# Last value products moved into the next head, and near units of two quarters with one pass for sum and maximum

## The chip, the cores and the metric

The kernel runs on one core of a Trainium2 chip. The metric is the device time of one execution in microseconds, from the first to the last instruction with what the launch puts around them. Five engines work side by side and meet only through semaphores: TensorE (PE in the rows; PEld is its weight load), VectorE (DVE), ScalarE (ACT), GpSimd (POOL) and SyncE (SP), which here issues most transfers.

## What is computed

One transformer block on 2048 tokens of 128 features: a modulated attention with 16 heads of 8 features and relative positions, then a routed feed-forward part. The change touches only the attention:

```python
scores = einsum('bhqd,bhkd->bhqk', Q, K) * scale
rel_pos = clip(rel + 64, 0, 127); p2c_pos = clip(-rel + 64, 0, 127)
c2p = take_along_axis(einsum('bhqd,shd->bhqs', Q, pos_key) * scale, rel_pos, -1)
p2c = take_along_axis(einsum('bhkd,shd->bhks', K, pos_query) * scale, p2c_pos, -1)
probs = softmax(scores + c2p + swapaxes(p2c), axis=-1)
ctx = einsum('bhqk,bhkd->bhqd', probs, V)
```

Positions further apart than 64 all take the same end value of the tables, so only blocks near the diagonal need the gathered position terms; everywhere else the clipped value goes into a few extra rows of the matmul operands.

## The kernel before, in words

Queries and keys are cut into 16 tiles of 128. One head goes through two passes. Pass a (`unit_a` on TensorE) computes the scores to find each query's maximum. Pass b (`scores_b`, then `values_b`) computes them again, transposed, with the maximum already taken off, lets ScalarE take the exponential (L861) and multiplies the result by the values. Pass a of head ha runs among pass b of the head before it, hb = ha - 1: `merged` writes out one order by hand, in 17 steps, and TensorE and ScalarE both walk it. Step 0 holds seven units of pass a and nothing of pass b; each later step holds some five units (a near unit counts for two) and two halves of a key tile's scores. `LATER` fixes the order of the units: two near, four far, two near, four far, two strips, four far, two near, four far, two near, four far, two strips, four far, then far units and the next head's position tables.

A unit fills one bank of `at_ring`, which has three, in turn; TensorE waits in `free_ring` until the bank's last user is done. Far units are up to 448 keys of one query tile; VectorE takes their maximum straight out of the bank (L919). The 8 near units are one quarter (64 keys) of the 256 keys around the diagonal for eight query tiles: 64-column products (L736) and, summed into the same bank, transposed blocks of the gathered key term `p_win` (L741). VectorE adds the gathered query term `c_win` and writes the sum to `win` in SBUF (L911), waits for its own semaphore, and then takes a maximum for each tile out of `win` (L916). The 4 strips are the 64 keys on either side; ScalarE copies them to `win` (L874), VectorE takes their maxima (L916).

At the end of a head VectorE takes the row maximum over all units (L923), TensorE turns it (L762, the third bank), and VectorE splits it into three bf16 parts (L929 to L938, semaphore `m_split`). SP and ScalarE send the parts as extra rows of the pass-b operand (L525); GpSimd subtracts the maximum from the near blocks, 16 tiles in turn (L646).

Value products of key tile j (L816, eight matmul rows of 512 columns) follow the scores of tile j + 1. Those of tiles 14 and 15 stand at the very end of the head's turn, behind the turn of the row maximum and ahead of the next head's first near unit. Then VectorE, behind its splits, waits for the last value product (semaphore `pv`) and copies `at_ctx` out (L944), ahead of the next head's first near unit in its own queue. SP sends the copy to memory (L622) at the end of its own turn.

## Time and profile before

| | us |
|---|---|
| median of three runs | 1823.97 (1823.64 to 1825.15) |
| the profiled execution, whole | 1822.57 |
| its span, first to last instruction | 1820.8 |
| one head in the steady part (row maximum to row maximum, 495.35 to 563.62) | 68.27 |

The profiled execution is 1.4 us below the median, and 1.8 us of it lie outside the span. The page gives a busy share for each engine over the whole span and a strip of 40 slices; the views called windows, timeline and transfers come from the same execution. In the windows view each engine has its busy time and, in brackets, its instructions. PEclk is the granted TensorE clock, where 1.00 is 2.4 GHz and 0.50 is 1.2 GHz.

### The profile page before, as it was taken

The page shows a single profiled execution, that of the slowest core. Times are in us where ns is not written, and L with a number is a line of the kernel's source. Part 1 is how long each engine was busy: PE and PEld are TensorE (multiplying, and loading weights), DVE is VectorE, ACT ScalarE, POOL GpSimd, SP SyncE. Part 2 cuts the span into 40 slices and gives each one's busy share as a digit, 9 for nine tenths or more (in the row PEclk, how much of TensorE's full clock was granted, in tenths as well). Part 3 has the DMA queues.
Part 4 walks back from the last instruction along what each step waited for, and adds up shares of the span by engine and source line. Part 5 has one row for each costly group of instructions (what it writes and reads, how often), then busy time and mean ns, then how long its engine had stood idle before and what let it go on. Part 6 is the DMA issues. An engine that isn't in the chain of part 4 may idle for free. (4 is left out here: it accounts for less than half of the span.)

```text
span 1820.8 us, 31236 instructions
## 1 busy us (share of the span) xinstructions
PE 1441.0 (79%) x10665; PEld 757.8 (42%) x10665; DVE 1293.9 (71%) x3592; ACT 1029.0 (57%) x1940; POOL 535.8 (29%) x625
## 2 busy tenths in 40 slices
PE   5465898998998998898898898873566665589996
PEld 3232343343343343343343343222345454467885
DVE  6475777777777777777777777606788998558784
ACT  1111654654654654654654654560487887639996
POOL 2405144244244244244244244132222222101111
PEclk9555988988988988988988988986677877899998
DMA  7798857757758757757757756000789999425443
GB/s 140 219 213 217 214 136 180 192 132 180 194 132 180 194 134 178 194 132 180 193 133 179 194 133 155 3 23 21 319 342 357 367 370 354 185 96 195 180 171 147
DMA packets 182662, 339.48 MB, mean 186 GB/s; under 512 B 20594, under 2 KB 159218, under 8 KB 174338
## 3 DMA queue, kind: packets, MB, share of 16 engines
q1 hardware_dynamic: 171778, 198.62, 43.8%
q0 software_dynamic: 9216, 138.94, 19.6%
q8 instruction: 78, 1.28, 0.3%
q14 instruction: 54, 0.44, 0.1%
q10 hardware_dynamic: 1536, 0.20, 0.1%
HBM read 257.04 MB, written 80.27 MB: 185 GB/s over the span
## 5 line engine op out<-in xcount | busy, mean ns | idle before, releaser
L861 ACT ACTIVATE at_prob<-at_scores 128x1024 f32<-128x1024 f32 x512 | 517.8, 1025 | 450.7 <-PE at_scores L787 449.4
L919 DVE TENSOR_REDUCE at_mx<-at_ring 128x1 f32<-128x416 f32 (+1 forms) x989 | 524.3, 586 | 209.5 <-PE at_ring L757 207.7
L646 POOL TENSOR_SCALAR at_win<-at_win,at_mrow 128x384 f32<-128x384 f32 x256 | 312.8, 1250 | 230.2 <-DVE at_mrow L923 230.2
L816 PE MATMUL at_ctx<-at_prob,at_vh 128*32 128x512 f32 x2048 | 292.9, 647 | 2.2 <-ACT at_prob L861 0.3
L1305 ACT ACTIVATE le_q_prod<-le_q_rows,le_q_hid 128x128 f32<-128x128 f32 x768 | 228.4, 387 | 90.4 <-DVE le_q_hid L1278 89.2
L1274 DVE CUSTOM_DVE_ANT_0 le_q_prod<-le_q_rows,le_q_token 128x128 f32<-128x128 f32 x768 | 214.4, 346 | 17.6 <-DMA le_q_rows<-in_v_leaves,le_q_index 7.3
L1369 PE MATMUL le_q_ps<-ident,le_q_prod 128*128 128x128 f32 x768 | 132.9, 346 | 115.5 <-ACT le_q_prod L1305 115.1
L653 POOL COPY at_ext<-at_ext 128x512 f32<-128x512 f32 x128 | 76.9, 616 | 492.6 <-ACT at_ext L847 492.6
L757 PE MATMUL at_ring<-at_ra,at_qa 57*128 57x416 bf16 (+7 forms) x586 | 178.3, 364 | 40.9 <-DVE at_mx L919 23.8
L757 PE MATMUL at_ring<-at_la,at_qa 57*128 57x416 bf16 (+9 forms) x587 | 153.9, 325 | 34.5 <-DVE at_mx L919 22.6
L1369 PEld LDWEIGHTS le_q_ps<-ident,le_q_prod 128*128 128x128 f32 x768 | 117.9, 181 | 132.9 <-ACT le_q_prod L1305 132.9
L793 PE MATMUL at_scores<-ident,at_win 128*128 128x128 f32 x736 | 156.9, 317 | 0.9 <-ACT at_prob L861 0.8
L787 PE MATMUL at_scores<-at_qb,at_lb 60*128 60x512 bf16 (+3 forms) x512 | 152.5, 412 | 4.6 <-DMA at_qb<-at_mpart 4.6
L916 DVE TENSOR_REDUCE at_mx<-at_win 128x7 f32<-128x448 f32 (+1 forms) x192 | 124.7, 664 | 29.4 <-ACT at_win L874 25.0
L787 PE MATMUL at_scores<-at_qb,at_rb 60*128 60x512 bf16 (+3 forms) x512 | 132.3, 346 | 0.0
L911 DVE TENSOR_TENSOR at_win<-at_ring,at_c_win 128x512 f32<-128x512 f32 (+1 forms) x125 | 83.9, 671 | 50.8 <-PE at_ring L741 48.0
L757 PEld LDWEIGHTS at_ring<-at_ra,at_qa 57*128 57x128 bf16 x586 | 50.6, 98 | 160.8 <-DVE at_mx L919 105.6
L757 PEld LDWEIGHTS at_ring<-at_la,at_qa 57*128 57x128 bf16 x587 | 41.4, 94 | 180.4 <-DVE at_mx L919 125.1
L793 PEld LDWEIGHTS at_scores<-ident,at_win 128*128 128x128 f32 x736 | 84.6, 152 | 58.4 <-issue 34.3
L741 PE MATMUL at_ring<-ident,at_p_win 64*128 64x64 f32 x968 | 103.7, 273 | 0.0
L741 PEld LDWEIGHTS at_ring<-ident,at_p_win 64*128 64x128 f32 x968 | 92.1, 181 | 0.0
L1630 ACT ACTIVATE mi_prod<-mi_rows,mi_hid 128x128 f32<-128x128 f32 x256 | 78.2, 389 | 0.5
(234 smaller groups left out, 1837.6 us busy)
## 6 DMA issues: line engine op xcount, KB each, us to landing
skew_scratch<-at_ext SPq DMA_DIRECT2D x128, 512.0 KB, 7.2
at_c_win<-skew_scratch SPq DMA_DIRECT2D x64, 512.0 KB, 8.8
at_p_win<-skew_scratch SPq DMA_DIRECT2D x128, 256.0 KB, 8.7
at_la<-k_left_stack SPq DMA_DIRECT2D x32, 240.0 KB
at_lb<-k_left_stack SPq DMA_DIRECT2D x32, 240.0 KB
at_qa<-q_stack SPq DMA_DIRECT2D x32, 228.0 KB
at_qb<-q_stack SPq DMA_DIRECT2D x32, 228.0 KB
at_ra<-k_left_stack SPq DMA_DIRECT2D x32, 192.0 KB
```

The costliest lines, as they stand in the source:

```text
L646: nc.gpsimd.tensor_scalar(near, near, mrow[:, pb, i:i + 1], None, ALU.subtract).then_inc(win_less, 1)
L741: last = nc.tensor.matmul(v[:, i - first, :], p_win[keys, j, c:c + P], ident[keys, keys], is_transpose=True, start=False, stop=True, skip_ ...
L757: last = nc.tensor.matmul(out[:, col:col + width], qa[rows, pa, P * i:P * (i + 1)], (la if is_left else ra)[rows, pa, k:k + width], start= ...
L787: return nc.tensor.matmul(scores[:, half, b, o:o + P * (e - i)], (lb if i > j else rb)[rows, pb, P * j:P * (j + 1)], qb[rows, pb, P * i:P ...
L793: return nc.tensor.matmul(scores[:, half, b, o:o + P], win[:, pb, i, off:off + P], ident[:], is_transpose=True, start=True, stop=True, ski ...
L816: last = nc.tensor.matmul(ctx_ps[32 * g:32 * (g + 1), :], vh[:, pb, j, :], prob[:, (2 * j + half) % 4, b * BANK:(b + 1) * BANK], start=(j ...
L861: nc.scalar.activation(prob[:, n % 4, :], scores[:, n % 2, :, :].rearrange("p b q -> p (b q)"), ACT.Exp, scale=SCALE).then_inc(exped, 1)
L916: nc.vector.reduce_max(mx[:, first:end, q + 1], kept, AX.X).then_inc(win_max, 1)
L919: nc.vector.reduce_max(mx[:, i, 6 + u:7 + u], bank(ha, pos)[:, 0:far_units(i)[u][0]], AX.X).then_inc(far_max, 1)
L1274: nc.vector.tensor_tensor_reduce(prod1[:, l, :], row[:, W1 + l * D:W1 + (l + 1) * D], token, 1.0, row[:, B1 + l:B1 + l + 1], ALU.mult, ALU ...
L1305: ins = nc.scalar.mul(prod2[:, s, l, :], rows[:, s, W2 + l * D:W2 + (l + 1) * D], hid[:, s, 2, l:l + 1])
L1369: end = nc.tensor.matmul(o, prod2[:, s, l, :], ident[:], is_transpose=True, start=False, stop=(l == LW - 1))
```

## The change

There are two parts. First, the value products of key tiles 14 and 15 of a head leave the end of that head's turn. They stand in step 0 of the next turn: tile 14 behind the next head's first two near units, tile 15 two far units later. The copy of `at_ctx` moves from VectorE to ScalarE, at the place of tile 15 in the order; SP sends that head's context one turn later. Waits that used the head's last `pv` to protect `win` use its last `score`. Second, a near unit is now four query tiles by two quarters (quarters 0 and 2, or 1 and 3) in place of eight tiles by one. VectorE handles it with four `tensor_tensor_reduce` calls, one for each query tile, 128 elements each (64 at the two ends): the sum goes to `win`, its maximum over both quarters to `mx`. The separate maximum of near units (L916) and the wait on its own semaphore go. TensorE frees a near bank after the fourth call.

```diff
+        def none_late(hb):
+            return hb is None or is_first(hb)
...
+                late = [("late", j) for j in (NT - 2, NT - 1)] if s == 0 and not none_late(hb) else []
...
+                us[2:2] = late[:1]
+                us[5:5] = late[1:]
...
+        def near_unit(w):
+
+            g, side = divmod(w, 2)
+            return g, side, [(i, c, 2 * c + side) for i in range(g * TG, (g + 1) * TG) for c in range(2)
+                             if not (i == 0 and 2 * c + side == 0) and not (i == NT - 1 and 2 * c + side == 3)]
...
-                if hb is not None:
-
+                for hb, pb in ([] if none_late(hb) else [(hb - 1, 1 - pb)]) + ([(hb, pb)] if is_last(hb) else []):
                     sp.wait_ge(ctx_kept, hb + 1)
...
-                    pe.wait_ge(near_kept, ha * N_WIN + n - N_TAB + 1)
+                    pe.wait_ge(near_kept, ha * N_KEPT + (n - N_TAB + 1) * TG)
...
-                    for group in range(max(first * 4 // NT - (q == 0), 0), min((end + (q == 3) + TG - 1) // TG, NT // TG)):
+                    g, side, blocks = near_unit(n - N_TAB)
+                    for group in range(max(g + side - 1, 0), min(g + side + 1, NT // TG)):
                         pe.wait_ge(p_in[group], (ha + 1) * 32)
...
+                    for i, c, q in blocks:
+                        nc.tensor.matmul(v[:, i % TG, c, :], qa[rows, pa, P * i:P * (i + 1)],
                                          la[rows, pa, P * i - SPAN + SPAN * q:P * i + SPAN * q],
+                                         start=((i, c, q) == blocks[0]), stop=False, skip_group_check=True)
+                    for i, c, q in blocks:
+                        j, at = i + (-1, 0, 0, 1)[q], P if q < 2 else 0
+                        last = nc.tensor.matmul(v[:, i % TG, c, :], p_win[keys, j, at:at + P], ident[keys, keys],
                                                 is_transpose=True, start=False, stop=True, skip_group_check=True)
...
+                    elif kind == "late":
+                        values_b(hb - 1, 1 - pb, n)
                     else:
                         scores_b(hb, pb, n)
-                        if n % 2 and n > 1:
+                        if n % 2 and n > 1 and (n < N_B - 1 or is_last(hb)):
                             values_b(hb, pb, n // 2 - 1)
-                if hb is not None:
+                if is_last(hb):
                     values_b(hb, pb, NT - 1)
...
+            def keep_context(hb, pb):
+
+                act.wait_ge(pv, (hb + 1) * NT)
+                if hb > 1:
+
+                    act.wait_ge(ctx_out[pb], (loads_of(hb, pb) - 2) * 8 * NB + 16)
+                nc.scalar.copy(ctx_sb[:, pb, :], ctx_ps[:]).then_inc(ctx_kept, 1)
...
-                            act.wait_ge(pv, (ha - 1) * NT)
+                            act.wait_ge(score, (ha - 1) * N_B)
...
+                            for i in range(g * TG, (g + 1) * TG):
+                                c = slice(int(i == 0 and side == 0), 2 - int(i == NT - 1 and side == 1))
+                                kept = win[:, pa, i, SPAN:SPAN + WIN].rearrange("p (c b k) -> p c b k", b=2, k=SPAN)
+                                added = c_win[:, i, :].rearrange("p (c b k) -> p c b k", b=2, k=SPAN)
+                                nc.vector.tensor_tensor_reduce(
+                                    kept[:, c, side, :], banked[:, i % TG, c, :], added[:, c, side, :], 1.0, -3.0e38,
+                                    ALU.add, ALU.max, mx[:, i, 1 + side:2 + side]).then_inc(near_kept, 1)
...
-                                nc.vector.tensor_tensor(kept, banked, c_win[:, first:end, SPAN * q:SPAN * (q + 1)], ALU.add
-                                                        ).then_inc(near_kept, 1)
-                                dve.wait_ge(near_kept, ha * N_WIN + n - N_TAB + 1)
...
-                if hb is not None:
-                    dve.wait_ge(pv, (hb + 1) * NT)
-                    if not isinstance(hb, int) or hb > 1:
-
-                        dve.wait_ge(ctx_out[pb], (loads_of(hb, pb) - 2) * 8 * NB + 16)
-                    nc.vector.tensor_copy(ctx_sb[:, pb, :], ctx_ps[:]).then_inc(ctx_kept, 1)
```

## Rows read from the trace of the kernel before

**Rows 1.** The page: busy time and share of engines; granted clock in 40 slices.

```profile
PE 1441.0 (79%) x10665; PEld 757.8 (42%) x10665; DVE 1293.9 (71%) x3592; ACT 1029.0 (57%) x1940; POOL 535.8 (29%) x625
...
PEclk9555988988988988988988988986677877899998
```

**Rows 2.** Windows view: fourteen heads together, from one row maximum to another.

```profile
core 0: us, PE busy (x) PEld busy (x) DVE busy (x) ACT busy (x) POOL busy (x), PEclk, DMA share, GB/s
...
224.77:1176.22 951.45, 850.96 (x6982) 349.49 (x6982) 694.96 (x1274) 531.32 (x609) 339.53 (x342) 0.88 0.64 160
```

**Rows 3.** Windows view, columns as in rows 2: two heads, three stretches each.

```profile
224.77:239.99 15.22, 11.88 (x116) 6.21 (x117) 12.46 (x23) 4.11 (x6) 14.70 (x13) 0.77 0.67 126
239.99:255.34 15.35, 14.81 (x152) 6.87 (x151) 12.73 (x22) 8.94 (x11) 5.09 (x5) 0.89 0.39 103
255.34:290.44 35.10, 31.67 (x237) 10.61 (x235) 24.44 (x47) 25.09 (x30) 4.81 (x8) 1.00 0.85 230
495.35:510.69 15.34, 12.17 (x116) 6.34 (x117) 12.47 (x24) 4.12 (x6) 14.82 (x13) 0.74 0.70 140
510.69:528.51 17.82, 17.28 (x152) 8.23 (x151) 12.74 (x22) 9.04 (x11) 4.97 (x5) 0.75 0.35 92
528.51:563.62 35.11, 31.68 (x237) 10.61 (x235) 24.45 (x47) 25.09 (x30) 4.81 (x8) 1.00 0.84 216
```

**Rows 4.** Timeline, VectorE: start, duration (us), line, operation; idle before it in brackets.

```profile
495.35 0.32 DVE L923 TENSOR_REDUCE at_mrow<-at_mx 128x16 f32<-128x160 f32 x1
...
497.84 0.57 DVE L938 CAST at_mpart<-at_mleft 16x128 bf16<-16x128 f32 x1
498.88 0.69 DVE L944 COPY at_ctx_sb<-at_ctx 128x512 f32<-128x512 f32 x1 [0.47 <-PE at_ctx L816]
499.67 0.62 DVE L911 TENSOR_TENSOR at_win<-at_ring,at_c_win 128x448 f32<-128x448 f32 x1
...
500.87 0.68 DVE L911 TENSOR_TENSOR at_win<-at_ring,at_c_win 128x512 f32<-128x512 f32 x1
...
502.19 2.21 DVE L919 TENSOR_REDUCE at_mx<-at_ring 128x1 f32<-128x448 f32 x4
```

**Rows 5.** Timeline, TensorE, the same head change.

```profile
496.55 2.26 PE L816 MATMUL at_ctx<-at_prob,at_vh 128*32 128x512 f32 x16
498.74 0.37 PE L736 MATMUL at_ring<-at_la,at_qa 57*128 57x64 bf16 x7
...
501.61 0.36 PE L757 MATMUL at_ring<-at_ra,at_qa 57*128 57x448 bf16 x1 [0.89 <-DVE at_win L911]
502.86 0.55 PE L757 MATMUL at_ring<-at_ra,at_qa 57*128 57x448 bf16 x1 [0.89 <-DVE at_mx L919]
```

**Rows 6.** Windows view, columns as in rows 2, cut where the granted clock changes.

```profile
499.40:502.82 3.42, 1.62 (x21) 0.77 (x14) 3.25 (x7) 0.00 (x0) 3.42 (x4) 0.97 0.15 30
502.82:519.88 17.06, 16.29 (x125) 8.49 (x125) 12.27 (x21) 6.95 (x8) 12.84 (x12) 0.51 0.66 140
...
233.16:243.40 10.24, 9.50 (x71) 4.42 (x68) 8.00 (x15) 4.90 (x6) 10.24 (x9) 0.51 0.84 157
```

**Rows 7.** Timeline, VectorE, in the later leaves stage: two `tensor_tensor_reduce` calls.

```profile
1320.01 0.34 DVE L1274 CUSTOM_DVE_ANT_0 le_q_prod<-le_q_rows,le_q_token 128x128 f32<-128x128 f32 x1
1320.28 0.07 DVE L1274 DVE_READ_ACCUMULATOR2_ANT le_q_hid<- 128x1 f32 x1
1320.28 0.34 DVE L1274 CUSTOM_DVE_ANT_0 le_q_prod<-le_q_rows,le_q_token 128x128 f32<-128x128 f32 x1
```

**Rows 8.** Groups by line: 128 elements, out of SBUF (L1141), out of PSUM (L1741).

```profile
L1741 DVE SCALAR_TENSOR_TENSOR mi_y<-mi_mixed,mi_den,xf 128x128 f32<-128x128 f32 x16 | 5.6, 350 | 29.0 <-PE mi_mixed L1539 29.0
...
L1141 DVE SCALAR_TENSOR_TENSOR no_h<-x_nat,no_mv,no_mod 128x128 f32<-128x128 f32 x16 | 4.3, 347 | 0.0
```

**Rows 9.** Timeline, ScalarE: the first exponential of the next head.

```profile
507.40 1.02 ACT L861 ACTIVATE at_prob<-at_scores 128x1024 f32<-128x1024 f32 x1 [9.71 <-PE at_scores L787]
```

**Rows 10.** Transfers by line: queue, issues, KB, median us from issue to landing.

```profile
at_qb<-at_mpart SPq DMA_DIRECT2D x48, 4.0 KB, 2.0
```

More of the change, by code:

```diff
@@ L74 @@
 N_STRIP = 4
+N_KEPT = 2 * NT
 N_NEAR = N_TAB + N_WIN + N_STRIP
@@ L727, in unit_a @@
                 if n < N_TAB + N_WIN:
-                    q, first, end = window_tiles(n - N_TAB)
-                    for group in range(max(first * 4 // NT - (q == 0), 0), min((end + (q == 3) + TG - 1) // TG, NT // TG)):
+                    g, side, blocks = near_unit(n - N_TAB)
+                    for group in range(max(g + side - 1, 0), min(g + side + 1, NT // TG)):
                         pe.wait_ge(p_in[group], (ha + 1) * 32)
-                    v = out.rearrange("p (i k) -> p i k", k=SPAN)[:, 0:end - first, :]
-                    keys = slice(SPAN * (1 - q % 2), SPAN * (2 - q % 2))
+                    v = out.rearrange("p (i c k) -> p i c k", c=2, k=SPAN)
+                    keys = slice(SPAN * (1 - side), SPAN * (2 - side))
                     rows = slice(keys.start, keys.start + ROW_M)
-                    for i in range(first, end):
-                        nc.tensor.matmul(v[:, i - first, :], qa[rows, pa, P * i:P * (i + 1)],
+                    for i, c, q in blocks:
+                        nc.tensor.matmul(v[:, i % TG, c, :], qa[rows, pa, P * i:P * (i + 1)],
                                          la[rows, pa, P * i - SPAN + SPAN * q:P * i + SPAN * q],
-                                         start=(i == first), stop=False, skip_group_check=True)
-                    for i in range(first, end):
-                        j, c = i + (-1, 0, 0, 1)[q], P if q < 2 else 0
-                        last = nc.tensor.matmul(v[:, i - first, :], p_win[keys, j, c:c + P], ident[keys, keys],
+                                         start=((i, c, q) == blocks[0]), stop=False, skip_group_check=True)
+                    for i, c, q in blocks:
+                        j, at = i + (-1, 0, 0, 1)[q], P if q < 2 else 0
+                        last = nc.tensor.matmul(v[:, i % TG, c, :], p_win[keys, j, at:at + P], ident[keys, keys],
                                                 is_transpose=True, start=False, stop=True, skip_group_check=True)
@@ L853, in run @@
                 for kind, n in merged(ha, hb):
+                    if kind == "late":
+                        if n == NT - 1:
+                            keep_context(hb - 1, 1 - pb)
+                        continue
                     if kind == "a":
@@ L880, in run @@
                     send_rows(nc.scalar, pa, 0)
+                if is_last(hb):
+                    keep_context(hb, pb)
             iterations(act, run)
@@ L898, in run @@
                             dve.wait_ge(unit, ha * N_COUNTED + counted_to(ha, pos))
-                        if n < N_NEAR:
+                        if n < N_TAB + N_WIN:
+                            g, side, _ = near_unit(n - N_TAB)
+                            dve.wait_ge(c_in[g], (ha + 1) * 16)
+                            if n == N_TAB and isinstance(ha, int) and ha == 0:
+                                dve.wait_ge(made, 1)
+                            if n == N_TAB and not (isinstance(ha, int) and ha < 2):
+                                dve.wait_ge(score, (ha - 1) * N_B)
+                            banked = bank(ha, pos).rearrange("p (i c k) -> p i c k", c=2, k=SPAN)
+                            for i in range(g * TG, (g + 1) * TG):
[5 more added lines that the diff above has]
+                                    ALU.add, ALU.max, mx[:, i, 1 + side:2 + side]).then_inc(near_kept, 1)
+                        elif n < N_NEAR:
@@ L900, in run @@
                             q, first, end = window_tiles(n - N_TAB)
                             kept = win[:, pa, first:end, SPAN * (q + 1):SPAN * (q + 2)]
-                            if n < N_TAB + N_WIN:
-                                for group in range(first // TG, (end + TG - 1) // TG):
-                                    dve.wait_ge(c_in[group], (ha + 1) * 16)
-                                if n == N_TAB and isinstance(ha, int) and ha == 0:
-                                    dve.wait_ge(made, 1)
-                                if n == N_TAB and not (isinstance(ha, int) and ha < 2):
-                                    dve.wait_ge(pv, (ha - 1) * NT)
-                                banked = bank(ha, pos)[:, 0:SPAN * (end - first)].rearrange("p (i k) -> p i k", k=SPAN)
-                                nc.vector.tensor_tensor(kept, banked, c_win[:, first:end, SPAN * q:SPAN * (q + 1)], ALU.add
-                                                        ).then_inc(near_kept, 1)
-                                dve.wait_ge(near_kept, ha * N_WIN + n - N_TAB + 1)
-                            else:
-                                dve.wait_ge(strip_kept, ha * N_STRIP + n - N_TAB - N_WIN + 1)
```

9 lines of the change are left out of this document (5 added, 4 removed).

## The prediction, made before the changed kernel was built or run

> **What bounds the kernel now.** I began with the page. No engine is full: TensorE is busy 79% of the span, VectorE 71% [rows 1]. The granted clock comes next in the same rows: through the attention part it goes 9, 8, 8 over and over, so part of each head runs at 1.2 GHz. The windows view then gives the size of the part that the change touches: from the row maximum of head 1 to that of head 15 there are fourteen heads in 951.45 us, 67.96 each, with VectorE busy 694.96 and TensorE 850.96 [rows 2]. Neither is the bound alone; they hand three banks to each other, and the reader should look for stretches in which one of them sets the pace.
>
> Rows 3 cut two heads at the same three events: row maximum, first maximum of the first strips, first maximum of the second strips, next row maximum. Stretch one takes 15.22 and 15.34 us, stretch two 15.35 and 17.82, stretch three 35.10 and 35.11. So stretch three has nothing of the change in it and doesn't care what went before; I leave it at 35.1. In stretch one VectorE is busy 12.47 of 15.34, TensorE 12.17. In stretch two TensorE is busy 17.28 of 17.82 and VectorE only 12.74: there TensorE sets the end, and the two heads differ by 2.47 us with the clock at 0.89 and 0.75. Rows 6 show that in most heads the clock is half for 17.06 us from 7.5 us after the row maximum, in the other head for 10.24. Just before it fell TensorE was busy 1.62 of 3.42 us: that is the time when it waited for VectorE, twice 0.89 us [rows 5].
>
> Last, the timelines of the head change. VectorE ends its splits at 497.84 + 0.57 = 498.41, idles 0.47 for the last value product, copies the context in 0.69, and starts the next head's first near unit at 499.67 [rows 4]. TensorE runs the sixteen rows of value products 14 and 15 from 496.55 for 2.26 us and only then, at 498.74, the first near unit [rows 5], though its bank is long free.
>
> **Part one, the value products and the copy.** On VectorE: from the end of the splits, 498.41, to the first near sum, 499.67, lie 1.26 us [rows 4]. The copy and its wait go. The near unit is there in time: on TensorE 2.26 us of value products no longer stand ahead of it, so it starts at about 496.6 in place of 498.74; it took at most 499.67 - 498.74 = 0.93 us and is done well before 498.4. **Gain 1.26 us a head**, with nothing left ahead of VectorE but its own splits. On TensorE the work is the same, only later: 1.13 us behind the second near unit, 1.13 two far units on. There TensorE waits anyway: 15.34 - 12.17 = 3.17 us of stretch one are idle [rows 3], and the two waits of 0.89 stand just there [rows 5]. So I cost the moved products at nothing; if that cover were gone they would cost 2.26, and the part would lose 1.0. Who waits for the move: the third ring bank needs `m_split` (498.41) in either kernel, and by then TensorE is in product 14, so the first far unit comes at about 499.1; VectorE works on the two near units until 500.6 and doesn't see it. On ScalarE the copy stands behind the wait for product 15, and the next exponential is queued behind both. ScalarE idles 9.71 us until 507.40 there [rows 9]; the wait ends at about 501 and a copy of 512 columns takes less than the 1.02 us of an exponential of 1024. Free. The first exponential needs the last value product too (its buffer), again about 501 against 507. On SP the four context transfers stand in the same place of the queue, one head later; their buffer is used again two heads later. GpSimd's queue has nothing new. The row-maximum rows come through SP and land 2.0 us after issue [rows 10], so the first scores can't start before 498.41 + 2.0 = 500.4 and the time of the issues; their exponential starts at 507.40 [rows 9], and 2.3 us less (below) stays clear of that.
>
> **Part two, sum and maximum in one.** Before, a near unit of 512 columns holds VectorE from 500.87 to 502.19, 1.32 us, and one of 448 from 499.67 to 500.87, 1.20 [rows 4]. After, it is four calls. The trace of before has such calls, with 128 elements from SBUF: from one start to the next 1320.28 - 1320.01 = 0.27 us, the accumulator read included, which overlaps the next call [rows 7]. Is it dearer with one input in PSUM? Two-input operations on 128 elements take 347 ns from SBUF and 350 from PSUM [rows 8], so I take 0.275: **1.10 us a unit, gain 0.22** (0.1 for the short ones), 0.8 for the four near units of stretch one and 0.8 for those of stretch two. Bounds: 0.27 from the row of the same call; from above, 0.35 + 0.08, no overlap at all, 0.43, or 1.72 a unit. Against this stands a later release: a near bank was free after 0.68 us (the sum alone) and is now after 1.1. While VectorE is the one behind, TensorE waits longer for that bank and shorter for the next, and VectorE has other full banks; that costs nothing as long as VectorE never idles, which holds from 499.67 through the four far maxima that end at 502.19 + 2.21 = 504.40 [rows 4].
>
> A rule speaks against this part. The Trainium skill, VectorE: DVE Perf Modes, section on the TRN2 errata, says that small operations pay a fixed cost each, advises tiles of 512 or more, and gives 120 cycles of it for a PSUM source against 58 for SBUF. At 0.96 GHz its estimate would be (120 + 128) / 0.96 = 258 ns a call; with an accumulator read of 70 ns that does not overlap, 1.31 a unit, which is no gain. The rule's SBUF case, 194 ns plus 70, agrees with the 0.27 of rows 7. It is the third rival below.
>
> **The sum.** Stretch one: from above, VectorE alone: 3.06 to the end of the splits, 4 x 1.10 near, 2.21 + 2.07 for eight far maxima, 11.7 in place of 15.34, gain 3.6; TensorE's idle 3.17 is a limit as well while its clock is what it was. From below: 1.26 + 0.8 = 2.1 if all other gaps stay; VectorE's idle time in the stretch is 15.34 - 12.47 = 2.87, of which only 0.47 is the wait that goes. I take **2.3**, near the lower end, because TensorE's scores and strips stay between VectorE's last units. Stretch two is TensorE's. If the clock stays as it was, arriving earlier gives nothing more: 0. Rows 3 price a shorter half-clock time: 2.47 for a clock of 0.89 in place of 0.75, that is 17.82 x 0.25 x 2 = 8.9 us at half against 15.35 x 0.11 x 2 = 3.4, or 0.45 us gained for each us at half that goes. Without any half-clock time 8.9 x 0.45 = 4.0. I expect the shorter time of the head at 224.77: value products now lie in the stretch in which it was busy 1.62 of 3.42 us [rows 6]; but behind them there are still near units, strips and no value product until the fourth half of scores, so a fall remains likely. I take **2.2**, a little under 2.47. Together 4.5 a head, 14 x 4.5 = 63. Of the first head change (147.47) I count nothing: there the first scores wait for a transfer. In the tail after head 15 the value products are hidden already. 1822.57 - 63 = 1759.6 for an execution like the profiled one, and with the 1.4 between it and the median **1761**.
>
> **Rivals.**
> *The clock falls as before.* TensorE's busy share rises at the head change, but the low-density stretch (near units of 64 columns, strips) only moves. Then stretch two keeps its 17.8 and the gain is 2.3: 1824 - 32 = **1792**. For it: in rows 6 TensorE was busy 16.29 of 17.06 us and still at half clock; the order that it works through there, with the second near units, the strips and the first scores, is the same after the change. 27%.
> *No half clock near the head change.* 2.3 + 4.0 + about 0.5 in stretch one = 6.8, 14 x 6.8 = 95: **1729**. For it: what TensorE lacked before the fall was work, and it gets 2.26 us of it there. 22%.
> *The fused call has a fixed price that eats the pass it saves.* At 0.33 a call the unit costs 1.32 as before and part two gives nothing: 0.8 a head less, 1772 with the clock of the forecast. 8%.
> *Slower.* The same mechanism, further: in PSUM with its two-piece output the call doesn't overlap with the accumulator read, 0.43. A unit then takes 1.72, 0.4 more than before; four in stretch one cost 1.6 against the 1.26 of part one, and in stretch two TensorE waits 1.0 us longer for each near bank (0.68 to 1.72), of which I let 0.7 a head be felt. Net + 1.0 a head, 14 more: **1838**. It decides from 0.33 + 1.26 / 16 = 0.41 a call in stretch one. Against it: rows 8, and that the read shown in rows 7 lies beside the next call. 6%.
> *It does not do what it says:* product 14 or the copy stands before something that waits for it, say ScalarE's strip copies. The first exponential, which comes before those copies, has 9.71 us of idle time ahead of it [rows 9]; 2%, at **1824**.
>
> **How the numbers follow.** Forecast case 35%, clock as before 27%, no half clock 22%, fixed price 8%, slower 6%, nothing 2%. The range goes from under the full-clock case to over the clock-as-before case with a call at up to 0.33 (1792 + 11): **1724 to 1803**. Measurement of this kernel tells about 0.2%, 3.6 us. Faster by more than that: 0.35 + 0.27 + 0.22 + 0.08 = 0.92; within it 0.03; slower 0.05.
>
> **What would show it.** Right: ScalarE's copy at 5 to 6 us after the row maximum, VectorE's first near call less than 0.1 us after the splits, calls 0.27 apart out of PSUM, stretch one about 13.0, stretch three 35.1, and fewer than 17 us at half clock a head. Wrong: VectorE idle between near calls or behind them (the later release was felt), calls 0.33 or more apart, a clock that falls at the same place, or a stretch three that changes, since I assumed that nothing of it depends on what went before.

## The result, and the profile after

| | before | after |
|---|---|---|
| median, us | 1824.56 (1823.64 to 1825.5, 4 runs) | 1734.84 (1732.9 to 1736.9, 4 runs) |
| profiled execution: time, span | 1822.57, 1820.8 | 1733.03, 1731.2 |
| fourteen heads, from the row maximum of head 1 to that of head 15 | 951.45 | 862.29 |
| one steady head | 68.27 | 61.46 |

The ratio is 0.9508 (95% interval 0.9492 to 0.9525). The change takes 89.7 us off, where the forecast was 63. It lies in the range of 1724 to 1803, and nearer to the rival's 1729 than to the likeliest case's 1761. Of the 89.6 us of span, 89.2 lie in the fourteen heads.

The page of the changed kernel (its first busy line and the granted clock, as in [rows 1]):

```profile
PE 1366.4 (79%) x10665; PEld 723.3 (42%) x10665; DVE 1226.6 (71%) x4344; ACT 1036.5 (60%) x1956; POOL 541.7 (31%) x625
...
PEclk9555999999999999899999999965787786899998
```

The clock strip, 9 8 8 over and over before, is now nearly all 9 in the attention part. The windows view puts numbers on it (columns as in [rows 2]): the fourteen heads, then the three stretches of one head at the same events as in [rows 3].

```profile
223.35:1085.64 862.29, 780.38 (x6982) 316.70 (x6982) 635.69 (x1933) 537.69 (x623) 339.08 (x342) 0.97 0.71 176
```

```profile
469.66:480.64 10.98, 9.31 (x115) 4.89 (x115) 9.70 (x46) 4.59 (x7) 10.45 (x9) 0.98 0.56 130
480.64:495.74 15.10, 14.46 (x151) 6.83 (x150) 11.16 (x47) 8.97 (x10) 9.32 (x9) 0.90 0.64 132
495.74:531.12 35.38, 31.88 (x243) 10.97 (x239) 24.54 (x47) 25.15 (x30) 4.79 (x8) 1.00 0.86 231
```

Against [rows 3]: stretch one 15.34 to 10.98, stretch two 17.82 to 15.10, stretch three 35.11 to 35.38. The granted clock over the fourteen heads went from 0.88 [rows 2] to 0.97. VectorE's busy time fell from 694.96 to 635.69 us, 4.2 a head, and the time fell by 6.4 a head, so something besides VectorE's work went.

VectorE's timeline at the head change, to be read beside [rows 4]:

```profile
469.66 0.32 DVE L954 TENSOR_REDUCE at_mrow<-at_mx 128x16 f32<-128x160 f32 x1
...
472.16 0.56 DVE L969 CAST at_mpart<-at_mleft 16x128 bf16<-16x128 f32 x1
472.38 0.34 DVE L940 CUSTOM_DVE_ANT_0 at_win<-at_ring,at_c_win 128x64 f32<-128x64 f32 x1
472.53 0.19 DVE L940 DVE_READ_ACCUMULATOR2_ANT at_mx<- 128x1 f32 x1
472.53 0.28 DVE L940 CUSTOM_DVE_ANT_1 at_win<-at_ring,at_c_win 128x128 f32<-128x128 f32 x1
472.74 0.08 DVE L940 DVE_READ_ACCUMULATOR2_ANT at_mx<- 128x1 f32 x1
472.74 0.28 DVE L940 CUSTOM_DVE_ANT_1 at_win<-at_ring,at_c_win 128x128 f32<-128x128 f32 x1
...
474.01 2.21 DVE L950 TENSOR_REDUCE at_mx<-at_ring 128x1 f32<-128x448 f32 x4
```

Two things are to be seen. The first near call starts at 472.38, 2.72 us after the row maximum, where the first near sum started after 4.32 [rows 4]; it even starts before the last split is recorded as over (472.16 + 0.56). And the calls start 0.21 us apart, not 0.27 as in [rows 7]: a unit holds VectorE for 0.85 us in place of 1.32.

TensorE and ScalarE in the same place ([rows 5] and [rows 9] answer to them):

```profile
470.67 0.37 PE L748 MATMUL at_ring<-at_la,at_qa 57*128 57x64 bf16 x7
...
471.96 1.07 PE L828 MATMUL at_ctx<-at_prob,at_vh 128*32 128x512 f32 x8
472.96 0.70 PE L769 MATMUL at_ring<-at_ra,at_qa 57*128 57x448 bf16 x2
473.59 1.07 PE L828 MATMUL at_ctx<-at_prob,at_vh 128*32 128x512 f32 x8
...
475.21 0.40 PE L748 MATMUL at_ring<-at_la,at_qa 57*128 57x64 bf16 x8 [0.17 <-DVE at_mx L950]
...
477.17 0.35 PE L769 MATMUL at_ring<-at_ra,at_qa 57*128 57x416 bf16 x1 [0.32 <-DVE at_mx L940]
...
478.52 0.35 PE L769 MATMUL at_ring<-at_ra,at_qa 57*128 57x416 bf16 x1 [0.16 <-DVE at_mx L950]
...
479.51 0.87 PE L762 MATMUL at_ring<-at_la,at_qa 57*128 57x64 bf16 x12 [0.43 <-DVE at_mx L950]
```

```profile
474.73 0.58 ACT L860 COPY at_ctx_sb<-at_ctx 128x512 f32<-128x512 f32 x1 [2.72 <-PE at_ctx L828]
478.24 1.94 ACT L887 ACTIVATE at_prob<-at_scores 128x1024 f32<-128x1024 f32 x2 [2.93 <-PE at_scores L799]
```

The near units start at 470.67, 1.0 us after the row maximum instead of 3.4; value products 14 and 15 stand at 471.96 and 473.59, and behind them TensorE's waits for VectorE are 0.17, 0.32, 0.16 and 0.43 us, where it waited twice 0.89 us before. ScalarE's copy starts 5.1 us after the row maximum and 2.9 us of idle time are left before its next exponential.

The clock still falls once a head, but in thirteen of the fourteen heads for 3.42 us in place of 17.06 [rows 6]; in the one from 715.46 to 779.99 it is half for 10.24 us. The windows view, cut just before and at that time:

```profile
477.00:480.42 3.42, 2.54 (x26) 1.22 (x26) 2.95 (x14) 2.18 (x3) 3.42 (x4) 0.96 0.58 138
480.42:483.84 3.42, 3.42 (x22) 1.08 (x17) 2.73 (x5) 2.50 (x4) 3.42 (x4) 0.54 0.97 176
```

Ahead of the fall TensorE was busy 2.54 of 3.42 us, where it was 1.62 of 3.42 before the change [rows 6]; the fall comes 10.4 to 11.0 us after the row maximum; before the change it came some 7.4 us after it in thirteen heads and 8.2 in the first.

### The profile page after: what moved, and what is told of

Its sections match the earlier page's. It is cut to its first block and busy times, and to the rows that moved or that the text cites. A ratio compares the mean times of both kernels' runs of the same rounds, so it can differ in the third digit from the quotient of the medians.

```text
span 1731.2 us, 31955 instructions
## 1 busy us (share of the span) xinstructions
PE 1366.4 (79%) x10665; PEld 723.3 (42%) x10665; DVE 1226.6 (71%) x4344; ACT 1036.5 (60%) x1956; POOL 541.7 (31%) x625
## 5 line engine op out<-in xcount | busy, mean ns | idle before, releaser
L828 PE MATMUL at_ctx<-at_prob,at_vh 128*32 128x512 f32 x2048 | 282.5, 625 | 0.5 <-ACT at_prob L887 0.4
L769 PE MATMUL at_ring<-at_ra,at_qa 57*128 57x416 bf16 (+7 forms) x586 | 167.8, 337 | 10.7 <-DVE at_mx L940 5.7
L805 PE MATMUL at_scores<-ident,at_win 128*128 128x128 f32 x736 | 148.7, 303 | 0.9 <-ACT at_prob L887 0.8
L799 PE MATMUL at_scores<-at_qb,at_lb 60*128 60x512 bf16 (+3 forms) x512 | 137.5, 374 | 4.8 <-DMA at_qb<-at_mpart 4.7
L940 DVE CUSTOM_DVE_ANT_1 at_win<-at_ring,at_c_win 128x128 f32<-128x128 f32 x468 | 106.3, 286 | 35.9 <-PE at_ring L753 24.7
L805 PEld LDWEIGHTS at_scores<-ident,at_win 128*128 128x128 f32 x736 | 80.6, 145 | 54.8 <-issue 30.9
L753 PE MATMUL at_ring<-ident,at_p_win 64*128 64x64 f32 x968 | 83.7, 234 | 0.0
L869 ACT COPY at_ext<-at_ring 128x512 f32<-128x512 f32 x115 | 64.6, 588 | 19.3 <-PE at_ring L727 10.9
L753 PEld LDWEIGHTS at_ring<-ident,at_p_win 64*128 64x128 f32 x968 | 72.7, 146 | 0.0
```

Of the source, the lines that this page charges most:

```text
L753: last = nc.tensor.matmul(v[:, i % TG, c, :], p_win[keys, j, at:at + P], ident[keys, keys], is_transpose=True, start=False, stop=True, ski ...
L769: last = nc.tensor.matmul(out[:, col:col + width], qa[rows, pa, P * i:P * (i + 1)], (la if is_left else ra)[rows, pa, k:k + width], start= ...
L799: return nc.tensor.matmul(scores[:, half, b, o:o + P * (e - i)], (lb if i > j else rb)[rows, pb, P * j:P * (j + 1)], qb[rows, pb, P * i:P ...
L805: return nc.tensor.matmul(scores[:, half, b, o:o + P], win[:, pb, i, off:off + P], ident[:], is_transpose=True, start=True, stop=True, ski ...
L828: last = nc.tensor.matmul(ctx_ps[32 * g:32 * (g + 1), :], vh[:, pb, j, :], prob[:, (2 * j + half) % 4, b * BANK:(b + 1) * BANK], start=(j ...
L940: nc.vector.tensor_tensor_reduce(kept[:, c, side, :], banked[:, i % TG, c, :], added[:, c, side, :], 1.0, -3.0e38, ALU.add, ALU.max, mx[:, ...
```

## The experiments

In all of them the fourteen heads are counted as above, and a ratio is to the kernel before. The theories: the **clock theory** says that most of the gain beyond VectorE's saved time comes from the TensorE clock, which falls for less time because TensorE has work at the head change. The **VectorE theory** says that VectorE's saved time is the gain, and the clock only follows.

### Each part alone

Part one alone (part_one), on the kernel before:

```diff
+                us[2:2] = late[:1]
+                us[5:5] = late[1:]
...
+                nc.scalar.copy(ctx_sb[:, pb, :], ctx_ps[:]).then_inc(ctx_kept, 1)
...
-                    nc.vector.tensor_copy(ctx_sb[:, pb, :], ctx_ps[:]).then_inc(ctx_kept, 1)
```

> The kernel before with part one alone: value products 14 and 15 in the next head's step 0, copy on ScalarE; near units as before. Clock theory (most of the gain beyond VectorE's time comes from a shorter half-clock time, because TensorE's idle time at the head change is filled): stretch one loses 1.3 us, stretch two some 2.5, 3.8 a head, 14 heads: about 1771 us, granted clock of the fourteen heads above 0.92. VectorE theory (the change saves VectorE's time only, the clock follows from that): 1.3 a head, about 1806 us, clock 0.88 as before.

Measured: 1776.91 us, ratio 0.9732 (0.9714 to 0.975), 49 us off.

```profile
224.34:1131.61 907.27, 816.11 (x6982) 329.14 (x6982) 680.66 (x1261) 538.65 (x623) 339.88 (x342) 0.92 0.68 168
```

The clock is 0.92 in place of 0.88 and the time near the 1771 of the clock theory; the other had said 1806. Heads come in a pattern of three lengths, and two of them in the trace show the size of the clock's share:

```profile
482.81:549.74 66.93, 60.79 (x501) 24.67 (x501) 48.69 (x90) 38.83 (x46) 24.62 (x25) 0.87 0.71 173
549.74:613.25 63.51, 56.94 (x501) 22.90 (x501) 48.58 (x91) 38.73 (x46) 24.62 (x25) 0.95 0.74 181
```

They run the same work; the first had 17.1 us at half clock, the second 6.8, and 3.42 us lie between them. VectorE's timeline in the first of them:

```profile
482.81 0.32 DVE L944 TENSOR_REDUCE at_mrow<-at_mx 128x16 f32<-128x160 f32 x1
...
485.51 0.62 DVE L932 TENSOR_TENSOR at_win<-at_ring,at_c_win 128x448 f32<-128x448 f32 x1
...
490.19 0.69 DVE L932 TENSOR_TENSOR at_win<-at_ring,at_c_win 128x512 f32<-128x512 f32 x1
...
495.94 1.21 DVE L937 TENSOR_REDUCE at_mx<-at_win 128x7 f32<-128x448 f32 x2 [1.03 <-ACT at_win L893]
```

The first near sum starts 2.70 us after the row maximum (4.32 before), and the strips' maximum after 13.13 (15.34 before): stretch one is 2.2 us shorter. The idle 0.54 us that VectorE had ahead of the third near sum is gone; in the kernel before it reads

```profile
504.93 0.69 DVE L911 TENSOR_TENSOR at_win<-at_ring,at_c_win 128x512 f32<-128x512 f32 x1 [0.54 <-PE at_ring L741]
```

Part two alone (part_two), on the changed kernel with part one undone:

```diff
-                late = [("late", j) for j in (NT - 2, NT - 1)] if s == 0 and not none_late(hb) else []
+                late = [("late", j) for j in (NT - 2, NT - 1)] if False else []
...
-                if is_last(hb):
-                    keep_context(hb, pb)
...
+                    nc.vector.tensor_copy(ctx_sb[:, pb, :], ctx_ps[:]).then_inc(ctx_kept, 1)
```

> The changed kernel without part one: value products and copy where they were, near units of two quarters with the fused call. A unit takes VectorE 0.85 us in place of 1.32, eight units 3.8 us a head. Clock theory: TensorE's idle time at the head change is left, so the clock falls as before; only the 1.9 us of stretch one are gained, about 1797 us. VectorE theory: nearly all 3.8 a head, about 1771 us.

Measured: 1784.96 us, ratio 0.9767 (0.9745 to 0.9788), 41 us off, between the two expectations.

```profile
227.96:1135.66 907.70, 823.80 (x6982) 334.99 (x6982) 652.23 (x1946) 529.25 (x609) 339.09 (x342) 0.91 0.68 168
```

The clock theory's 1797 was too high: the clock did not fall as before (0.91), though TensorE's gap at the head change is left. The fourteen heads are 951.45 - 907.70 = 43.8 us shorter (3.1 a head) and VectorE is busy 694.96 - 652.23 = 42.7 us less. That looks like VectorE's saving at its full worth, but heads that spent the same time at half clock tell another story. The half-clock time of a head is its length times twice what its clock lacks to 1.00. Two heads of this run, with 10.24 and 17.07 us at half clock:

```profile
487.25:551.70 64.45, 58.51 (x501) 23.92 (x501) 46.60 (x139) 38.07 (x45) 24.57 (x25) 0.92 0.74 179
551.70:618.66 66.96, 61.16 (x501) 24.98 (x501) 46.71 (x140) 38.12 (x45) 24.56 (x25) 0.87 0.69 174
```

The two heads of [rows 3] have the same 10.24 and 17.07 us at half clock and take 65.67 and 68.27. So with the half-clock time held equal, part two is worth 1.2 to 1.3 us a head; the other 1.8 or so of its 3.1 came with the half-clock time, which is 11.5 us a head on average here and was 16.6. Part one's head of 66.93 us above (17.07 at half clock) gives 1.3 in the same way. The changed kernel has one head with 10.24 us at half clock:

```profile
715.46:779.99 64.53, 58.73 (x501) 24.13 (x501) 45.55 (x138) 38.85 (x46) 24.56 (x25) 0.92 0.71 176
```

That is 1.1 us less than 65.67, though its half-clock time begins later in the head (10.4 us after the row maximum, not 8.2). Of the 6.4 us a head that the whole change gains, then, about 1.1 to 1.3 are there at equal half-clock time, and some 5, an estimate, came with the 12.7 us a head that no longer run at half clock (16.6 to 3.9 on average). The two parts alone take off 49 + 41 = 90 us, together 89.7; that the totals add up does not mean that each part saves its engine's time independently of the other, since what VectorE saves at equal half-clock time (1.3 and 1.2 alone, 1.1 together) does not add.

### More work for TensorE, and a shorter time

The kernel before (filled) with rows that nobody needs, in the two places of products 14 and 15; the products themselves stay at the end:

```diff
+                late = [("fill", j) for j in (NT - 2, NT - 1)] if s == 0 and not none_late(hb) and ha is not None else []
...
+            def fill(hb, pb, j):
+                pe.wait_ge(v_ok, hb + 1)
+                pe.wait_ge(exped, hb * N_B)
+                for g in range(NB):
+                    half, b = divmod(g, 2)
+                    nc.tensor.matmul(scores[32 * g:32 * (g + 1), 0, b, :], vh[:, pb, j, :],
+                                     prob[:, (2 * j + half) % 4, b * BANK:(b + 1) * BANK], start=True,
+                                     stop=True, skip_group_check=True)
```

> The kernel before with twice eight more matmul rows of the value products' shape in step 0, at the two places where the changed kernel has value products 14 and 15. Their result is overwritten by the next scores; nothing else is moved, so TensorE does 2.26 us more a head and VectorE the same. Clock theory: the half-clock time gets shorter, stretch two loses 2 to 4 us a head, about 1770 to 1796 us although there is more work. VectorE theory: no gain, 1824 us or up to 14 x 1 us more.

Measured: 1790.58 us, ratio 0.9813 (0.979 to 0.9837): 35 us faster with 2.1 us more of TensorE work in each head. Its rows in the timeline, and its fourteen heads:

```profile
491.19 1.06 PE L832 MATMUL at_scores<-at_prob,at_vh 128*32 128x512 f32 x8
...
492.48 1.07 PE L832 MATMUL at_scores<-at_prob,at_vh 128*32 128x512 f32 x8
```

```profile
226.02:1143.42 917.40, 833.53 (x7206) 326.17 (x7206) 694.89 (x1274) 530.29 (x609) 339.88 (x342) 0.94 0.68 166
```

VectorE's busy time is 694.89 against 694.96: unchanged. The clock is 0.94. So TensorE's clock alone, with nothing saved on VectorE, can make a gain, and the theory that VectorE's time is the whole of it is out. This run is also a rough yardstick for part one: 35 of its 49 us can be had from the filling alone. The other 14, 1.0 a head, are near the 1.26 that were forecast for VectorE, but the two kernels don't have the same clock (0.94 and 0.92) nor the same work on TensorE.

### The copy alone (copy_act)

```diff
+                if hb is not None:
+                    keep_context(hb, pb)
...
-                    nc.vector.tensor_copy(ctx_sb[:, pb, :], ctx_ps[:]).then_inc(ctx_kept, 1)
```

> The kernel before with the context copy alone on ScalarE, at the end of its turn; value products stay at the end. The prediction booked 1.26 us a head for copy and wait together. If the copy itself is what costs, 0.69 x 14 = 10 us are gained, 1814 us. If TensorE's place of the value products is what costs (its first near unit starts at 498.74 and is ready only shortly before 499.6), the gain is at most 0.1 a head: 1823 us.

Measured: 1824.67 us, ratio 0.9991 (0.9981 to 1.0). VectorE after its splits:

```profile
499.86 0.56 DVE L948 CAST at_mpart<-at_mleft 16x128 bf16<-16x128 f32 x1
501.69 0.62 DVE L921 TENSOR_TENSOR at_win<-at_ring,at_c_win 128x448 f32<-128x448 f32 x1 [1.26 <-PE at_ring L741]
```

VectorE waits 1.26 us for TensorE's near unit, exactly what copy and wait took before. The 1.26 us are the value products' place on TensorE; VectorE's copy was hidden behind them.

### The layout without the fused call

The changed kernel, with sum and maximum as two operations on the new units (unfused):

```diff
-                                nc.vector.tensor_tensor_reduce(
-                                    kept[:, c, side, :], banked[:, i % TG, c, :], added[:, c, side, :], 1.0, -3.0e38,
-                                    ALU.add, ALU.max, mx[:, i, 1 + side:2 + side]).then_inc(near_kept, 1)
...
+                            for a0, a1, c in pieces:
+                                ins = nc.vector.tensor_tensor(kept[:, a0:a1, c, side, :],
+                                                              banked[:, a0 - g * TG:a1 - g * TG, c, :],
+                                                              added[:, a0:a1, c, side, :], ALU.add)
+                            ins.then_inc(near_kept, 1)
+                            dve.wait_ge(near_kept, ha * N_WIN + u + 1)
+                            for a0, a1, c in pieces:
+                                nc.vector.tensor_reduce(mx[:, a0:a1, 1 + side], kept[:, a0:a1, c, side, :], AX.XY, ALU.max)
```

> The changed kernel with near units of two quarters kept, but sum and maximum as two operations of 512 columns again, as before the change (two pieces more in the first and the last near unit). If part two's gain is the fused call, VectorE holds a unit for 1.32 in place of 0.85 us: stretch one 1.9 us longer, the clock a little worse, near the kernel with part one alone: about 1777 us. If it is the new layout (each near unit waits for fewer transfers, its bank is handed over otherwise), the time stays near the changed kernel's 1735 us.

Measured: 1780.9 us, ratio 0.976 (0.9739 to 0.9781), beside part one's 1776.91. The clock in its fourteen heads is 0.92, like part one's. Part two is the fused call; the layout brings nothing by itself. One of its heads, with 10.24 us at half clock:

```profile
813.57:877.86 64.29, 57.98 (x501) 23.58 (x501) 48.81 (x95) 38.70 (x46) 24.56 (x25) 0.92 0.72 179
```

The changed kernel's head with as much at half clock took 64.53 us with VectorE busy 45.55 us, 3.3 less than here. At equal half-clock time the fused call on top of part one gains nothing that these heads show (the half-clock time begins 7.0 us after the row maximum here and 10.4 there); the 45.4 us between the fourteen heads of the two kernels (907.66 and 862.29) would then all have come with the half-clock time that went, because a faster VectorE makes TensorE wait less. That is read from single heads and not from a run of its own.

### How firm the clock's gain is

The remaining kernels move or add work on TensorE and leave VectorE's work as it is in the changed kernel. First, eight more unneeded rows in the changed kernel, in step 1 (after_filled):

```diff
+                if s == 1 and not none_late(hb) and ha is not None:
+                    us[3:3] = [("fill", NT - 1)]
```

> The changed kernel with eight more matmul rows of the value products' shape behind the first half of scores in step 1, some 9 us after the row maximum, where TensorE still waits for VectorE; the result is overwritten by the next scores. Clock theory: the last 3.4 us of half clock a head go, worth about 0.45 x 3.4 = 1.5 us, less what 1.07 us of work delays beyond TensorE's 0.9 us of waits there: 1714 to 1735 us with a granted clock near 1.0 in the fourteen heads. VectorE theory: 0 to 1 us a head slower, up to 1750 us.

Measured: 1726.77 us, ratio 0.9471 (0.9445 to 0.9497).

```profile
224.37:1076.43 852.06, 771.76 (x7094) 312.17 (x7094) 635.50 (x1933) 538.71 (x623) 339.14 (x342) 1.00 0.71 179
```

In the profiled execution, the fastest of the four, the clock is 1.00 over fourteen heads (one of them has 3.41 us at half clock) and a steady head takes 60.82 us in place of 61.46, with 1.07 us of TensorE work more. Stretches one and two of a steady head, against 10.98 and 15.10 of the changed kernel:

```profile
468.03:479.60 11.57, 10.02 (x123) 4.99 (x124) 9.80 (x46) 4.70 (x7) 11.04 (x10) 1.00 0.54 110
479.60:493.47 13.87, 13.24 (x150) 6.45 (x149) 11.04 (x46) 8.91 (x10) 8.73 (x8) 1.00 0.60 133
```

The rows cost 0.59 us in stretch one, and stretch two gets 1.23 back. Next, product 15 and the copy go into step 1 with no added work (late_2_8), and in a second kernel (late_5_8) product 14 moves two far units later as well:

```diff
-                us[2:2] = late[:1]
-                us[5:5] = late[1:]
+                us[2:2] = first_late
+                us[2:2] = last_late
```

(`last_late` is product 15 in step 1; the second kernel has `us[4:4] = first_late`.)

> The changed kernel with value product 15 (and the context copy with it) moved later: into step 1, behind its second unit and ahead of the first scores; product 14 stays behind the second near unit. The same work as in the changed kernel. Clock theory: product 15 now lies where extra rows kept the clock up in the kernel with filling, so most of the 3.4 us of half clock a head go without extra work: 1710 to 1730 us, if the gap that it leaves in step 0 doesn't bring the fall there. If it does, the time lies above 1735. VectorE theory: place does not matter, 1735 us.

> As the kernel before, with product 14 two far units later as well (place of product 15 in the changed kernel). Clock theory: TensorE has a shorter run of work in the 3 us after the row maximum and a longer one from 4 to 9 us; 1710 to 1735 us. VectorE theory: 1735 us.

Measured: 1757.24 us, ratio 0.9629 (0.9598 to 0.9661), and 1780.17 us, ratio 0.9727 (0.9684 to 0.9769). For the first kernel this is the other branch of its expectation (the gap in step 0 brings the fall); for the second both theories had said 1735 or less and missed. Two neighbouring heads of the second kernel in one execution:

```profile
679.76:747.87 68.11, 62.19 (x501) 25.50 (x501) 45.76 (x139) 39.00 (x46) 24.56 (x25) 0.85 0.67 164
747.87:809.50 61.63, 55.22 (x501) 22.62 (x501) 45.61 (x139) 38.65 (x46) 24.56 (x25) 0.97 0.78 189
```

The same instructions take 68.11 us with the clock at half for 20.5 us and 61.63 with 3.4. The clock now falls some 4 us after the row maximum, behind the place that product 14 left, and in six of the fourteen heads stays down for 20 us and more, through the near units and strips. In the first kernel it mostly falls 6 to 8 us after the row maximum. A longer run of work later does not make up for it: the same work in another place is 22 and 45 us slower.

Then the pieces of scores and value products spread over each step, without (spread) and with the extra rows (spread_filled):

```diff
+                if hb is not None and s > 1 and (s < STEPS - 1 or is_last(hb)):
+                    ks.append(("v", s - 2))
```

> The changed kernel with one more edit: within each step a tile's value products no longer follow the second half of scores at once; the three pieces (two halves of scores, value products) are spread evenly among the step's units. In stretch three of the changed kernel TensorE is busy 31.9 of 35.4 us, and VectorE waits 0.4 to 2.1 us at a time while scores and value products pass. If these waits come from the two standing together, TensorE's own waits shrink: 1 to 2 us a head, 1707 to 1721 us. If the bound there is TensorE's work or the exponentials, no change: 1735 us.

> Scores and value products spread evenly among the units, as in the kernel named spread, and the eight extra rows of after_filled in step 1. Spread alone was slower and its half-clock time moved between 3 and 14 us from head to head. If spreading itself is harmless and only the clock's falls made it slow, this one comes to the time of after_filled or below, 1705 to 1730 us. If spreading costs TensorE or ScalarE time of its own, it stays above 1740 us.

Measured: 1768.48 us, ratio 0.9661 (0.9607 to 0.9716), and 1775.5 us, ratio 0.9695 (0.9634 to 0.9756). The first missed. The second lies on the side of its expectation that meant a cost of the spreading itself, but its heads show another reason. Two neighbouring heads of the second:

```profile
425.82:486.12 60.30, 54.84 (x509) 22.39 (x509) 45.42 (x138) 38.27 (x46) 24.51 (x25) 0.97 0.75 183
486.12:555.53 69.41, 62.46 (x509) 23.89 (x509) 45.71 (x138) 38.45 (x46) 24.51 (x25) 0.83 0.72 174
```

60.30 us is shorter than the 60.82 of the kernel that has the same extra rows and no half-clock time, so the spreading costs no time of its own there; but the next head takes 69.41 at a clock of 0.83, and in both spread kernels falls also come some 31 to 37 us after the row maximum, where the other kernels have none. What in the spread order brings them stays open.

Last, half the extra rows (half_filled; the cut is against the kernel with eight), beside the changed kernel on the same chip (after_again):

```diff
-                for g in range(NB):
+                for g in range(NB // 2):
```

> As after_filled, with four extra matmul rows in step 1 in place of eight, 0.53 us of TensorE a head. If that is enough to keep the clock, the 3.4 us of half clock go at half the price: at or up to 5 us below the 1726.8 us of after_filled. If it is not enough, the time is the changed kernel's 1735 us, or up to 7 more for the added rows. VectorE theory: 1735 us.

> The changed kernel once more, on the chip of the run with four extra rows, so that the two can be compared side by side: 1735 us and a ratio of 0.951, and most heads with 3.4 us of half clock.

Measured: 1739.27 us, ratio 0.9526 (0.9513 to 0.9539), and 1741.07 us (1735.91 to 1754.46), ratio 0.9545 (0.9518 to 0.9572). Four rows make no difference to the time that can be told, though the trace shows one: eleven of the fourteen heads have no half-clock time and take 60.8 to 61.4 us (the last 59.1), but two have 10.24 us of it and take 64.9 and 65.4. The changed kernel itself spreads over 18 us from run to run; in its profile two of the fourteen heads had 10.2 us at half clock and took 64.8 and 64.6 us, the others 61.5. Eight rows (ratio 0.9471) stay ahead of the changed kernel (0.9508 and 0.9545), but the two were not run side by side, and the intervals 0.9445 to 0.9497 and 0.9492 to 0.9525 touch: the 0.4% is likely, not shown.

## Why the prediction was right, and where it was not

The two mechanisms were named: VectorE is released earlier, and the clock falls for less time. Their sizes were less well met: stretch one was forecast at about half of what it gave and stretch two at four fifths, so the 63 us of the forecast became 89.7.

**Part one on VectorE, 1.26 us: right in size, the cause half right.** Stretch one of the kernel with part one alone is 13.14 us in place of 15.34, 2.2 less. Of these 1.62 are at the first near unit: the 1.26, and 0.36 because VectorE starts it before the last split is recorded as over. The rest, 0.6, is the idle time ahead of the third near unit. I had booked copy and wait on VectorE and the place of the products on TensorE as one item; the copy alone turned out to be worth 0.

**Part one on TensorE, "I cost the moved products at nothing": right.** With part one alone TensorE still idles 13.13 - 10.82 = 2.31 us of stretch one (3.17 before), and with the half-clock time in it at anything from 2.5 to 5.3 us the stretch is 13.14 us in every head: VectorE sets its end, and the moved products are not felt. In the changed kernel 10.98 - 9.31 = 1.67 us of idle time are left.

**Part two, 0.22 us a unit from 0.275 a call: mis-sized.** The term was taken from a call with both inputs in SBUF [rows 7]; this one, with one input in PSUM, starts every 0.21 us. The two differ in more than the memory: that call multiplies and sums, from a start value in SBUF, and this one adds and takes a maximum, from a constant. Which of these makes the 0.06 us is not shown. A unit gains 0.47, twice the forecast: 1.9 us for the four of stretch one in place of 0.8. The bound "VectorE alone, 11.7" had the same term in it and was broken: measured 10.98. With 0.212 a call and the start 0.34 earlier it would have been 11.7 - 1.0 - 0.34 = 10.4. The rival of a fixed price, 0.33 a call, is out with the same 0.21. The Trainium skill (VectorE: DVE Perf Modes, the TRN2 errata section) gives VectorE a fixed cost of 120 cycles for a source in PSUM and 58 for one in SBUF. The 0.258 us a call that the prediction estimated from it is near the recorded duration of 0.28, but not the 0.21 from one start to the next, which is what a unit costs; and here the call out of PSUM is the shorter one, against 0.27 out of SBUF.

**Stretch one, 2.3 forecast, 4.36 measured.** The step that missed is "near the lower end": 2.2 of part one and about 2.2 of part two add up. The prediction kept the clock out of this stretch, though 8.0 of its 15.34 us ran at half clock and 0.5 do now. How far that matters: in the kernel late_2_8, which does the same work a little later, the stretch takes 11.31 us in a head without half-clock time and 14.04 in one with 7.65 us of it in the stretch. With VectorE faster the clock shows here, where with part one alone it did not.

**Stretch two, 2.2 forecast, 2.72 measured, by the mechanism named.** The half-clock time shrank further than to the 10.24 us that I expected, to 3.4. The price of 0.45 us for each us at half clock was right for this stretch. It is 13.87 us long with no half-clock time in it (after_filled; 13.88 in such a head of late_2_8, which has no extra rows), 15.10 with 2.9 us (the changed kernel), 17.82 with 9.0 (the kernel before), and in the changed kernel's one long head, with 9.6 us,

```profile
726.58:744.62 18.04, 17.41 (x151) 8.24 (x150) 11.23 (x47) 9.14 (x10) 9.17 (x9) 0.74 0.54 120
```

Against the stretch with none that is 0.42 to 0.44 for each us, in kernels with and without the change, and the 4.0 booked for a stretch two without half-clock time are 17.82 - 13.87 = 3.95. Over a whole head the price is lower where some of the half-clock time lies in a stretch one that VectorE ends: part one's heads with 17.1 and 6.8 us differ by 3.42, 0.33; those with both products later, with 20.5 and 3.4, by 6.48, 0.38; the changed kernel's with 10.2 and 3.4 by 3.1 (64.5 and 61.5), 0.45.

**Stretch three, unchanged: off by 0.27** (35.11 to 35.38), and a stretch three that changes was among the signs of being wrong. It comes with the fused call: 35.39 with part two alone, 35.12 without the fused call (unfused). It is where the stretch begins that moved: VectorE is idle 0.26 us ahead of its first operation and not 0.62, and from 9 us on its later waits for TensorE are the same to 0.01 us in both kernels, 0.27 further from that first operation.

**The sum.** 4.36 + 2.72 - 0.27 = 6.8 a steady head against 4.5. The rival with no half clock near the head change had the same 6.8, but out of other terms (2.3 + 4.0 + 0.5), and the clock still falls once; that the measured time is so near its 1729 is chance. The rival "the clock falls as before" is out with 0.97 for 0.88, and that the change doesn't do what it says with the copy at 5.1 us and the calls where they were meant to be. The slower one, a call of 0.43, is out by a factor of two.

## What to carry to other kernels

Where two engines hand banks to each other, look at what the granted clock did after each gap of TensorE: here a gap of 2 us was followed by 17 us at half clock, and with 12.7 us less of it a head some 5 of the 6.4 us gained a head came (an estimate). Work that was moved into the gap paid twice, and even useless rows there made this kernel 1.9% faster. A saving on an engine is not worth its own length: the fused call freed 3.3 us of VectorE a head, and as far as heads with equal half-clock time show, what it gained came by way of TensorE's clock. Take the place as seriously as the amount, and look at several heads of one execution: neighbouring ones can differ by 10% with the same instructions, and two heads with equal half-clock time, from two kernels, show what an edit is worth apart from the clock. Before booking an operation's duration as a gain, look for what else would hold the next one up: the copy that took 0.69 us was worth nothing alone.

## What was not expected of the hardware

A `tensor_tensor_reduce` of 128 elements that adds and takes a maximum, with one input in PSUM, starts every 0.21 us, accumulator read included, against 0.27 for one that multiplies and sums, with both inputs in SBUF. TensorE at 1.2 GHz was busy for nearly all of 17 us (16.29 of 17.06, [rows 6]) without getting 2.4 GHz back, while in the changed kernel the same mix of scores, strips and value products, begun at full clock, lost it for 3.4 us only. And a head's length does not settle by itself: it came out within 0.1 us in twelve of fourteen heads of the kernel before, in a pattern of three (63.5, 64.1, 66.9) with part one alone, and in one of two (61.6, 68.1) for much of the kernel with both products moved later.
